# Row sums of squared queries and turnings of keys issued between the products of a projection, in a transformer tower on eight cores

## What was changed

In four pairs of jobs that share a slot, TensorE issues the products of the one between the products of the other: `v00` with `rs0`, `v11` with `rs1`, `kt0` with `k10`, `v10` with `kt1`. The sums and turnings begin after the first product of the values; for the keys, one turning goes ahead of the first product. The work and the number of instructions on the data are as before. In the first image only `v11` with `rs1` is woven (its other pairs lie in different slots or in another order), and there `v11` is moved ahead of `rs1` in the list, which also turns the two banks around. Which job waits on which semaphore is as before, but the wait of the second job of a pair now stands between the products of the first.

```diff
--- before.py
+++ after.py
@@ -912,7 +912,7 @@
 FIRST_FRONT = [("xt", -3, "dve"), ("k00", -1, "act"), ("k01", -1, "act"), ("qt0", 0, "dve"), ("qt1", 0, "dve"),
                ("u", 1, "dve"), ("rs0", 1, "dve"), ("kt0", 2, "dve"), ("v00", 2, "dve"), ("v01", 3, "dve"),
                ("kt1", 4, "dve"), ("k10", 5, "act"), ("k11", 5, "act"), ("qt2", 6, "dve"), ("qt3", 6, "dve"),
-               ("v10", 7, "dve"), ("rs1", 8, "dve"), ("v11", 8, "dve"), ("kt2", 9, "dve"), ("kt3", 10, "dve")]
+               ("v10", 7, "dve"), ("v11", 8, "dve"), ("rs1", 8, "dve"), ("kt2", 9, "dve"), ("kt3", 10, "dve")]
 
 NEXT_FRONT = [("lc", -4, "act"), ("xt", -4, "dve"), ("k00", -3, "act"), ("k01", -2, "act"), ("qt0", 2, "dve"),
               ("qt1", 3, "dve"), ("u", 3, "dve"), ("v00", 4, "dve"), ("rs0", 4, "dve"), ("v01", 5, "dve"),
@@ -1508,6 +1508,81 @@
                 elif b.add > 0:
                     values(b + -1, HEADS + slot - AV_LAG)
 
+            def project(b, name, n):
+
+                half, t = int(name[1]), int(name[2])
+                col = {"k": KC, "v": VC}[name[0]] + half * 512
+                c, (i, j) = n // 3, PARTS[n % 3]
+                return mm(front.bank(b, name)[:, :], xnt16[:, i, c, t * P:(t + 1) * P], wt.w16[j][:, c, col:col + 512],
+                          start=(n == 0), stop=(n == 5))
+
+            def sum_squares(b, half, n):
+
+                t, pair = n // 4, n % 4
+                lo = t * 8 + 2 * pair
+                return mm(front.bank(b, f"rs{half}")[:, lo:lo + 2], qsq[pair // 2][:, pair % 2, t * P:(t + 1) * P],
+                          wt.head_blocks[:, 0:P:DH], start=True, stop=True)
+
+            def turn_keys(b, j, n):
+
+                pr, t = n // 2, n % 2
+                lo = (2 * j + pr) * P
+                return tr(front.bank(b, f"kt{j}")[:, n * P:(n + 1) * P], ks[:, t, lo:lo + P], ident[:, :])
+
+            def values_with_sums(b, v_job, half):
+
+                front.wait_bank(pe, b, v_job)
+                project(b, v_job, 0)
+                front.wait_bank(pe, b, f"rs{half}")
+                wait(pe, s["qsquare_ready"], b, 4, 2 * half + 2)
+                for n in range(8):
+                    last = sum_squares(b, half, n)
+                    if n < 4:
+                        project(b, v_job, n + 1)
+                    if n == 4:
+                        project(b, v_job, 5).then_inc(s["front_ready"], 1)
+                last.then_inc(s["front_ready"], 1)
+
+            def keys_with_turning(b, j, k_job):
+
+                front.wait_bank(pe, b, f"kt{j}")
+                wait(pe, s["kn_ready"], b, 4, 2 * (j // 2) + 2)
+                turn_keys(b, j, 0)
+                front.wait_bank(pe, b, k_job)
+                for n in range(1, 4):
+                    project(b, k_job, n - 1)
+                    last = turn_keys(b, j, n)
+                last.then_inc(s["front_ready"], 1)
+                for n in range(3, 6):
+                    last = project(b, k_job, n)
+                last.then_inc(s["front_ready"], 1)
+
+            def values_with_turning(b, v_job, j):
+
+                front.wait_bank(pe, b, v_job)
+                project(b, v_job, 0)
+                front.wait_bank(pe, b, f"kt{j}")
+                wait(pe, s["kn_ready"], b, 4, 2 * (j // 2) + 2)
+                for n in range(3):
+                    turn_keys(b, j, n)
+                    project(b, v_job, n + 1)
+                project(b, v_job, 4)
+                project(b, v_job, 5).then_inc(s["front_ready"], 1)
+                turn_keys(b, j, 3).then_inc(s["front_ready"], 1)
+
+            WOVEN = {("v00", "rs0"): lambda b: values_with_sums(b, "v00", 0),
+                     ("v11", "rs1"): lambda b: values_with_sums(b, "v11", 1),
+                     ("kt0", "k10"): lambda b: keys_with_turning(b, 0, "k10"),
+                     ("v10", "kt1"): lambda b: values_with_turning(b, "v10", 1)}
+
+            def front_jobs(b, names):
+
+                if tuple(names) in WOVEN:
+                    WOVEN[tuple(names)](b)
+                else:
+                    for n in names:
+                        front_job(b, n)
+
             def front_job(b, name):
 
 
@@ -1526,15 +1601,12 @@
                                       xn[par][:, t, c * P:(c + 1) * P], ident[:, :])
                 elif name[0] in "kv" and name[1] in "01":
 
-                    half, t = int(name[1]), int(name[2])
-                    col = {"k": KC, "v": VC}[name[0]] + half * 512
                     if name == "k00":
                         front.wait_copied(pe, b, "xt")
                     if b.add == 0 and name == "v00":
                         pe.wait_ge(s["value_weights_split"], 1)
-                    for n, (i, j, c) in enumerate((i, j, c) for c in range(LC) for i, j in PARTS):
-                        last = mm(bank[:, :], xnt16[:, i, c, t * P:(t + 1) * P], wt.w16[j][:, c, col:col + 512],
-                                  start=(n == 0), stop=(n == 5))
+                    for n in range(6):
+                        last = project(b, name, n)
                 elif name == "u":
 
                     cls.wait_copied(pe, 1)
@@ -1553,20 +1625,14 @@
 
                     half = int(name[2])
                     wait(pe, s["qsquare_ready"], b, 4, 2 * half + 2)
-                    for t in range(TT):
-                        for pair in range(4):
-                            lo = t * 8 + 2 * pair
-                            last = mm(bank[:, lo:lo + 2], qsq[pair // 2][:, pair % 2, t * P:(t + 1) * P],
-                                      wt.head_blocks[:, 0:P:DH], start=True, stop=True)
+                    for n in range(8):
+                        last = sum_squares(b, half, n)
                 elif name[:2] == "kt":
 
                     j = int(name[2])
                     wait(pe, s["kn_ready"], b, 4, 2 * (j // 2) + 2)
-                    for pr in range(2):
-                        for t in range(TT):
-                            lo = (2 * j + pr) * P
-                            last = tr(bank[:, (pr * TT + t) * P:(pr * TT + t + 1) * P], ks[:, t, lo:lo + P],
-                                      ident[:, :])
+                    for n in range(4):
+                        last = turn_keys(b, j, n)
                 elif name == "lc":
 
                     wait(pe, s["lc_ready"], own, 1, 1)
@@ -1671,7 +1737,7 @@
                 last.then_inc(s["back_ready"], 1)
 
             images(pe, attention,
-                   lambda b, slot: [front_job(b, n) for n in in_slot(FRONTS[b.add], slot)],
+                   lambda b, slot: front_jobs(b, in_slot(FRONTS[b.add], slot)),
                    back_work, rows=class_rows.tensor, directions=cls.tensor)
 
         @block.scalar
```

## What the kernel has to compute

```python
xn = ln_w * (x - mean) / jnp.sqrt(var + 1e-05) + ln_b
q = xn @ Wq
k, v = jnp.split(xn @ Wkv, 2, axis=-1)
q = _rmsnorm(q, q_gamma, scale)      # t * rsqrt(mean(t*t) + 1e-8) * scale * gamma, by head
k = _rmsnorm(k, k_gamma, scale)
attn = jax.nn.softmax(jnp.einsum('bhid,bhjd->bhij', q, k), axis=-1)
out = jnp.einsum('bhij,bhjd->bhid', attn, v)
return out.transpose(0, 2, 1, 3).reshape(b, s, h * dh) @ Wo
```

## Where the time went without the edit

| what | value |
| --- | --- |
| time, median of 3 runs | 365.58 us (365.29 to 367.21) |
| profiled execution, its own time | 364.98 us |
| span of its slowest core (core 1) | 363.2 us |
| spans of the 8 cores | 351.0 to 363.2 us |
| TensorE products, busy | 307.4 us, 85% of the span |
| TensorE weight loads, busy | 218.4 us, 60% |
| VectorE, busy | 264.7 us, 73% |
| ScalarE, busy | 243.4 us, 67% |
| GpSimd, busy | 201.8 us, 56% |
| TensorE's share of the chain that ended last | 42% |

### Its profile

One profiled execution on the slowest core, in us unless ns is written; L12 is line 12 of the kernel. 1 busy time (PEld: TensorE's weight loads), 2 busy tenths in 40 slices (PEclk: granted clock), 3 DMA queues, 4 the chain that ended last, 5 costly groups with the idle time before them and its releaser, 6 DMA issues.

```text
span 363.2 us, 8277 instructions; the slowest of 8 cores (351.0 to 363.2 us)
## 1 busy us (share of the span) xinstructions
PE 307.4 (85%) x2923; PEld 218.4 (60%) x2923; DVE 264.7 (73%) x805; ACT 243.4 (67%) x618; POOL 201.8 (56%) x178
## 2 busy tenths in 40 slices
PE   2696367999696799997999999898997898999865
PEld 1696353464364377664767666666775686885632
DVE  5799998734766764878578468979958777575776
ACT  4698362233976485895766679977779989278524
POOL 6499990080499295379166635955682864163020
PEclk9999999967865585787788678799999978799988
DMA  6993022710222242223345214333352344156000
GB/s 177 292 306 128 0 73 86 64 17 3 60 58 58 61 89 58 60 59 87 60 60 87 59 29 75 58 84 78 73 105 58 89 76 98 34 76 157 3 29 29
DMA packets 76689, 28.63 MB, mean 79 GB/s; under 512 B 72404, under 2 KB 74712, under 8 KB 76520
## 3 DMA queue, kind: packets, MB, share of 16 engines
q1 hardware_dynamic: 76504, 28.07, 35.4%
q10 hardware_dynamic: 144, 0.03, 0.0%
HBM read 9.21 MB, written 2.10 MB: 31 GB/s over the span
## 4 chain that ended last, share of the span: by engine, by line
PE 42%; DVE 17%; ACT 12%; issue 6%; POOL 4%; DMA 1%; DVEq 0%; ACTq 0%; SPq 0%; POOLq 0%
PE bank L1536 10%; PE bank L1608 6%; DVE i_scaled L1819 4%; PE bank L1550 4%; PE bank L1478 4%; PE bank L1497 3%; ACT i_e L1686 3%; PE bank L1559 3%; DVE i_g L2042 3%; ACT turning L1781 3%; PE bank L1638 2%; ACT i_kt L1736 1%; ACT i_qt L1731 1%; PE bank L200 1%; PE bank L1568 1%
## 5 line engine op out<-in xcount | busy, mean ns | idle before, releaser
L1447 POOL TENSOR_TENSOR k_w<-i_e,k_w 128x512 f16<-128x512 f32 x64 | 74.0, 1159 | 83.6 <-ACT k_w L1703 78.5
L1686 ACT ACTIVATE i_e<-bank,i_nb,i_rq 128x256 f32<-128x256 f32 x128 | 71.1, 565 | 9.1 <-DVE i_scaled L1819 9.1
L1819 DVE TENSOR_SCALAR_CACHE_REDUCE i_scaled<-bank,i_nrq,i_nru 128x256 f32<-128x256 f32 x128 | 64.0, 538 | 3.4 <-PE bank L1478 3.4
L1536 PE MATMUL bank<-k_w,i_xnt 128*128 128x512 f16 x192 | 59.0, 455 | 7.3 <-DVE i_xnt L1903 6.2
L1497 PEld LDWEIGHTS bank<-i_v,k_w 128*128 128x128 f16 x768 | 32.4, 105 | 15.9 <-issue 14.0
L1703 ACT ACTIVATE k_w<-i_e 128x512 f16<-128x512 f32 x64 | 40.3, 629 | 1.5
L1497 PE MATMUL bank<-i_v,k_w 128*128 128x64 f16 x768 | 37.1, 203 | 3.9 <-DVE d_w_t L1846 3.2
L1536 PEld LDWEIGHTS bank<-k_w,i_xnt 128*128 128x128 f16 x192 | 20.1, 112 | 32.3 <-issue 19.8
L1608 PE MATMUL bank<-k_wo,d_w_t 128*128 128x256 f32 x128 | 35.8, 427 | 0.0
L1478 PE MATMUL bank<-i_kt,i_qt 64*128 64x256 f16 x384 | 32.4, 313 | 0.0
L1550 PE MATMUL bank<-i_xnt,k_w 128*128 128x256 f16 x192 | 26.0, 293 | 4.6 <-DVE i_v L1925 2.7
(11 more groups left out here) (276 smaller groups left out, 662.7 us busy)
## 6 DMA issues: line engine op xcount, KB each, us to landing
k_w<-wkv SPq DMA_DIRECT2D x2, 1024.0 KB, 14.5
d_w_t<-wqk_t SPq DMA_DIRECT2D x1, 2048.0 KB, 22.9
k_w<-wq SPq DMA_DIRECT2D x1, 1024.0 KB, 9.3
k_wo<-wo SPq DMA_DIRECT2D x1, 1024.0 KB, 25.9
tokens<-turning SPq DMA_DIRECT2D x4, 256.0 KB, 2.2
k_w<-k_w SPq DMA_TRANSPOSE x64, 2.8
out<-x_all SPq DMA_DIRECT2D x4, 256.0 KB, 2.3
x_all<-tokens SPq DMA_DIRECT2D x16, 48.0 KB
```

The costliest lines, as they stand in the source:

```text
L1447: pool.tensor_tensor(lo, e[h % EXP_BUFS][:, :, :], hi, ALU.subtract).then_inc(s["plo_ready"], 1)
L1536: last = mm(bank[:, :], xnt16[:, i, c, t * P:(t + 1) * P], wt.w16[j][:, c, col:col + 512], start=(n == 0), stop=(n == 5))
L1686: run(e[h % EXP_BUFS][:, t, :], score_bank(b, h)[:, t * SEQ:(t + 1) * SEQ], ACT.Exp, scale=rq[b.parity][:, t, h:h + 1], bias=nb[:, t, h:h ...
L1819: ts(scaled[t][:, :], score_bank(b, h)[:, t * SEQ:(t + 1) * SEQ], nrq[:, t, h:h + 1], nru[:, t, h:h + 1], ALU.mult, ALU.min, accum_out=nb[ ...
```

## Expected

TensorE was taken to pace the images, busy 85% of the span with 42% of the last chain. Its sum, 3.0 + 0.3 - 1.65 = +1.65 us, about half on the path (+0.9 us), gave 366.4 us, range 363.2 to 369.0.

## Measured

Slower: a run takes 1.2% more time than it did.

| | before | after |
| --- | --- | --- |
| time, median (range) | 366.39 us (365.29 to 367.84) | 371.23 us (370.46 to 371.94) |
| profiled execution, its own time | 364.98 us | 370.46 us |
| span of its slowest core | 363.2 us (core 1, clock 0.851) | 368.7 us (core 4, clock 0.850) |
| spans of the 8 cores | 351.0 to 363.2 us | 356.1 to 368.7 us |
| TensorE products, busy | 307.4 us | 305.6 us |

The ratio is 1.0118, 95% interval 1.007 to 1.0167; the medians differ by 4.8 us. In some executions of any kernel, the traced one of the kernel before among them, the cores of one die are granted a lower clock than the others or the time lies over 1.5% above that kernel's fastest; the ratios leave these out and so need not equal the quotient of two medians.

The account below looks back on a forecast made before the run.

Parts of the forecast that it names:

- what the wait costs the end: v11 with rs1, images 1 to 3: five products pushed behind the wait for qt3's bank, +1.0 us each, half reaching the end.
- the half: Whole kernel: about half of TensorE's +1.65 us was to reach the end, +0.9 us.
- The gains: Three blocks rs0 at 0.35 us and six of turnings at 0.1 us, images 1 to 3: 1.65 us saved.
- float32 loads cost time: Row sums and turned keys: float32 weight loads partly exposed, 0.14 us per short product; weaving would hide some.
- The first image: Image 0: rs1 changes to v10's bank and waits for VectorE's copy, about 0.3 us more after the weaving's gain.
- The way out to the other side: If every float32 load hides and qt3's wait falls into TensorE's later 1.93 us wait for i_xnt, 363.3 us.

## Review

### Why the prediction was wrong

The prediction was 366.4 us, range 363.2 to 369.0, on a time before of 365.6: slower by 0.8 us. The medians differ by 4.8 us (371.23 against 366.39 us, ratio 1.0118).

**Main cause.** In the last values of an image (v11), woven with the second row sums (rs1), the wait for the PSUM bank that qt3 leaves to the sums now comes after v11's first product, not after its sixth. v11 used to fill that wait. Now TensorE stands for 1.31 us in image 1 and 2.27 in image 3 (before: none on TensorE's products, and 1.20), v11 is done 4.1 us after its first product began and not 1.7 (image 1), and everything that stands in order behind it is late, TensorE's own next scores and ScalarE first. On a third chip, with this pair alone woven, the kernel before got slower by 1.8% (0.8 to 2.8; 357.96 and 360.74 us against 353.75). With nothing woven at all and only the wait moved behind the first product it took 356.09 us in its fastest execution and 361.6 to 361.9 in three others, against 350.75 to 355.44. With the other three pairs woven and this one in blocks it lost 0.5% (0.1 to 1.0). In the traces of these kernels heads 3 to 7 of images 1 to 3 took 58.5, 59.0 and 56.8 us at alike lost clock (8.7, 8.5 and 9.0 us). By the exponentials' starts, 4.6 of the 5.7 us between the two traces stand in the three stretches of five heads that hold this pair (3.1 of 6.8 on a second chip). This cause is shown for these stretches; the rest of the loss goes with the clock and is not traced to a cause.

**The step that failed: what the wait costs the end.** The prediction saw the wait in the right place: five products of v11 are pushed behind it, +1.0 us of TensorE's time in each of images 1 to 3, 3.0 in all. It then took half of that as reaching the end, from TensorE's shares of the span and of the last chain. Both the size and the half failed. From v11's first product to TensorE's next scores it took 1.1, 1.3 and 1.9 us longer in images 1, 2 and 3, 4.3 in all (4.2 on the second chip); at a full clock in image 1 it was only 0.64 (3.87 to 4.51 us, second chip). Against these 4.3 us, 4.6 stood in the heads' starts by head 7 (on the second chip 3.1 against 4.2): all, or three quarters, not half. Two things were left out. One is what stands behind v11. TensorE's scores do, and so does ScalarE, which copies v11 ahead of head 3's exponentials: after the change it stands 1.52 us for v11 in image 1. The waits of the whole trace after (us in total, times, longest us):

```profile
ACT i_v L1787 <- PE bank L1516: 20.5, 13, 5.5
...
PE bank L1523 <- DVE i_qt L1995: 5.4, 4, 2.3
```

And before:

```profile
ACT i_v L1721 <- PE bank L1536: 17.9, 11, 5.4
...
PE bank L1559 <- DVE i_qt L1929: 1.2, 1, 1.2
```

With v11 early enough for ScalarE but the wait still ahead of its last five products, head 3 was prompt (2.6 us after head 2) and head 4 was late instead (5.6 us, 4.2 in blocks), so ScalarE decides only where the loss shows, and TensorE's lost time is not halved on its way. The other is the clock: in the last image it fell after the longer idle time, and the later products of v11 ran at the lower level, 0.66 us for a product and a sum that take 0.35 at the upper one. How much clock was lost is the smaller part: cores that lost the same 3.4 us in heads 3 to 7 of the last image took 15.9 us before and 17.4 after (15.8 and 17.2 on the second chip), 1.5 of the 1.9 us there (means of four and seven cores on each chip). Where in the stretch the clock is low was not set apart.

**The gains failed too.** The prediction credited 1.65 us to the weaving of rs0 and of the turned keys. The saving on TensorE is real and larger than estimated for the sums (3.61 us became 3.07 for v00 with rs0 at a clock of 0.81, so 0.54, not 0.35) and nil for the turned keys, where 0.1 was estimated: k10 with four turnings takes 1.7 us either way at full clock. None of it arrives: at a full clock heads 12 to 15 take 15.62 us in blocks and 15.64 woven. Head 12 comes 0.7 us later (3.55 becomes 4.24) since v00 is done later, and head 13 gets 0.9 back (4.20 becomes 3.34). With the other three pairs alone woven the kernel was 0.5% slower, not faster. That float32 loads cost time was rightly read: in the trace before, at a clock of 0.81, 16 of them took 2.21 us, 0.14 each, and 12 float16 loads 0.57 us. The Trainium skill, TensorE: Matmul & The Clock Gate, Weight-path perf modes, states that fast weight loading does not serve FP32; the trace agrees.

**The first image.** There the two jobs also exchanged their PSUM banks, and the prediction put +0.3 us on that. Heads 3 to 7 of that image took 19.12 us before and 19.00 after: nothing.

**The way out to the other side.** The prediction's strongest case for a gain (363.3 us) was that the wait would fall into TensorE's later idle time for `i_xnt` (1.93 us on the core that was read). Over eight cores that idle time was 1.46 us before and 1.40 after in image 1, 1.64 and 1.76 in image 2: it took up nothing.

**What was not in the sum: more of the lower clock.** In the last image's heads 8 to 11, where nothing was changed, 1.9 us were added, on two chips alike, and the clock lost there grew by 1.9 us. The time of this stretch goes by the lost clock, whichever kernel ran: 13.5 us on cores that lost none, 16.4 to 16.8 on cores that lost 3.4 us, 18.3 to 18.4 on cores that lost 5.1. On the third chip neither the late pair alone nor the other three alone did this (16.0 us for the stretch in both; 15.9 before the change and 17.8 after on the first chip), and the wait moved alone gave 16.7. Why the clock is low there more often after the change was not settled.

**A weave without a wait.** Whether it costs anything by itself stays open. With v11 and rs1 one slot later, where no wait stands between their products, all four pairs woven took 372.95 us and all in blocks 363.15 (2.7%). ScalarE already stood for v11, which took 3.9 us instead of 2.4 there. But nearly all of the difference stood in the last image, where heads 3 to 7 lost 6.8 us of clock woven and 2.4 in blocks. The one core in blocks that lost 6.8 us too took 21.4 us, against 21.0 to 21.2 woven.

### What to carry to other kernels

Weaving job B between the products of job A makes A late by B's work, and by B's waits whole. Before doing it, look at who takes A's result next and what stands in order behind that, and put B's waits behind A's products: with five of the six ahead of the wait again, head 3 was as prompt as in blocks. A saving of a few tenths on the busiest engine was worth nothing here, where the first result of the pair came later: read the hand-over, not the busy time. Where TensorE's idle time grows, look at the clock rows behind it before taking any share for "absorbed". And where two kernels differ by their clock, compare cores that lost as much of it before giving the difference to the edit.

### What the runs showed of the hardware

- The same two kernels differ by 1.2% on one chip and by 3.5% on another. On the first, six of eight cores were granted 0.81 between the falls from about 75 to 235 us; on the second the clock was 1.00 between its falls, and the kernel before took 353.8 us where it took 366.4 on the first.
- The granted clock falls to 0.50 in spells of 3 to 17 us, and small changes of order move them: on the second chip, moving four us of work by one head, with nothing woven, cost 9.4 us (363.15 against 353.80 us), where the change studied here cost about 12 (366.15).
- What a fall to 0.50 costs can be read core by core: heads 8 to 11 of the last image took 13.5, 15.2, 16.8, 18.4 and 19.8 us on cores that lost 0, 1.7, 3.4, 5.1 and 6.8 us of clock there; where both kernels have such cores (1.7, 3.4 and 5.1 us) they agree within 0.5 us.
- A float32 transpose of 128 columns costs TensorE the same woven or not: at the upper clock four take about 0.45 us in a block, and each adds 0.11 us to a projection product (0.32 against 0.21 us).
